# Shared feed-forward of a mixture-of-experts layer in pieces of 512 tokens, placed among the steps of the last tiles and of the experts

### What is the reference?

```python
    x = _layernorm(x + _L0_attn_ref(x, W_qkv, W_o), axis=-1)            # 16 heads of 16, causal, rotary
    x = _layernorm(x + _L0_xattn_ref(x, ctx_2048, itok, ...), axis=-1)  # 16 heads, latent keys, windowed
    x = _layernorm(x + _L0_ffn_ref(x, ...), axis=-1)

def _L0_ffn_ref(hidden_states, gate_w, w_gate, w_up, w_down, sw_gate, sw_up, sw_down):
    E, K, I, IS, CAP = 16, 4, 176, 352, 128
    x = hidden_states.reshape(-1, h)                 # 2048 x 256
    scores = jax.nn.softmax(x @ gate_w.T, axis=-1)
    topk_w, topk_i = jax.lax.top_k(scores, K)        # 4 of 16 experts, weights normalised
    ...                                              # first CAP tokens of each expert: buf, wbuf
    xg = xpad[buf]
    gact = jax.nn.silu(jnp.einsum('ech,ehi->eci', xg, w_gate))
    mid = gact * jnp.einsum('ech,ehi->eci', xg, w_up)
    eout = jnp.einsum('eci,eih->ech', mid, w_down) * wbuf[..., None]
    y = jnp.zeros((T + 1, h), x.dtype).at[buf.reshape(-1)].add(eout.reshape(-1, h))[:T]
    shared = jax.nn.silu(x @ sw_gate) * (x @ sw_up) @ sw_down
    return (y + shared).reshape(b, s, h)
```

### What does the change do?

The shared feed-forward leaves the fifth stage. Each tile's transposed input is copied by DMA to a buffer of all 2048 tokens (x2T_all). Four units of 512 tokens run as f_gate, f_upper (three blocks of 128 hidden columns each, the weights padded from 352 to 384 columns, hidden dimension on the partitions; the middle is not transposed) and f_out (by 128 tokens). They stand in every engine's queue among the steps of the last tiles and of the experts. Their results stay on chip (y_shared) and are added in the closing part; the second DRAM buffer starts from a store of zeros for each tile. Weights of eight experts are loaded into a ring (six places of their own, two in buffers of self attention), the slots into a ring of eight, expert results into four buffers instead of two. First and last steps of all queues are written out in an order of their own, and the order inside the loop and the assignment of PSUM banks are new. The closing part reads the first DRAM buffer when its adds are done, without waiting for those of the second.

```diff
+SB = (SI + P - 1) // P
...
-D_RING = 4
+EW_OWN = 6
+EW_RING = 8
+EX_RING = 8
+F_TOK = 512
+F_TILES = F_TOK // P
+F_UNITS = NTOK // F_TOK
...
+        e_out = sb("e_out", [P, 4, CM])
...
+        fin_in = (cut((score_b, prob_b)), cut((x2T_all,)))
+        y_shared = [t[:, :] for t in (qk_cos, qk_sin, qk_rot, qk_sq)] + cut((prob_a,))
...
+            def keep_input(t):
+                eng.wait_ge(c_xT, t + 1)
+                eng.dma_start(x2T_all[:, :, bass.ds(t * P, P)], x2T[:, :, :]).then_inc(x2T_kept, 16)
+            def store_rows(t):
+                eng.wait_ge(c_row_x, t + 1)
+                eng.dma_start(y_dram[0][bass.ds(t * P, P), :], row[:, 0:CM]).then_inc(row_out_s, 16)
+                eng.dma_start(y_dram[1][bass.ds(t * P, P), :], empty_row[:, 0:CM]).then_inc(y_out_s, 16)
...
+            load_seg(0)
+            load_x(0)
+            load_rest()
+            load_xT(1)
+            load_ctx(0)
+            load_xT(2)
...
+            with eng.Fori(5, 16) as i:
+                load_xT(i)
+                load_x(i - 1)
+                load_ctx(i - 1)
+                swap_latents(i - 2)
+                load_seg(i - 1)
+                keep_input(i - 4)
+                store_rows(i - 4)
...
+            eng.wait_ge(f_down, TILES)
+            for n, y_in in enumerate((y0_in, y1_in)):
                 eng.wait_ge(d_added[n], 16 * E // 2)
+                yv = y_dram[n][0:NTOK, :].rearrange(tokens, p=P, j=FJ)
+                for g in range(FG):
+                    eng.dma_start(fin_in[n][g].rearrange("p (j c) -> p j c", c=CM), yv[g]).then_inc(y_in[g], 16)
...
-            def c_up(t, half):
-                eng.wait_ge(c_xT, t + 1)
-                if half == 1:
-                    if not isinstance(t, int) or t < TILES - 3:
-                        eng.wait_ge(a_v, t + 4)
-                for c in range(CC):
-                    mm = eng.matmul(bk_up[half][:, 0:2 * SH], x2T[:, c, :], wsh[:, c, 2 * SH * half:2 * SH * (half + 1)],
-                                    start=c == 0, stop=c == CC - 1)
-                mm.then_inc(c_gu_psum, 1)
...
-            def c_turn_mid(t):
-                eng.wait_ge(c_mid, 2 * t + 2)
-                if not isinstance(t, int) or t < TILES - 2:
-                    eng.wait_ge(b_rot, 2 * t + 6)
-                for c in range(3):
-                    n = min(P, SI - P * c)
-                    mm = turn(bk_mt[0:n, P * c:P * c + P], sh_mid[:, P * c:P * c + n])
-                mm.then_inc(c_midT_psum, 1)
-            def c_out(t):
-                eng.wait_ge(c_midT, t + 1)
-                for c in range(3):
-                    n = min(P, SI - P * c)
-                    mm = eng.matmul(bk_co[:, 0:CM], sh_midT[0:n, c, :], wshd[0:n, c, :], start=c == 0, stop=c == 2)
-                mm.then_inc(c_down, 1)
...
+            def f_gate(k):
+                unit, b = divmod(k, SB)
+                eng.wait_ge(x2T_kept, 16 * F_TILES * (unit + 1))
+                for c in range(CC):
+                    mm = eng.matmul(bk_fg[k % 2][:, :], wsh[:, c, P * b:P * b + P],
+                                    x2T_all[:, c, F_TOK * unit:F_TOK * (unit + 1)], start=c == 0, stop=c == CC - 1)
+                mm.then_inc(f_gate_psum, 1)
...
+            def f_upper(k):
...
+            def f_out(j):
+                unit, r = divmod(j, F_TILES)
+                eng.wait_ge(f_mid, SB * (unit + 1))
+                for b in range(SB):
+                    mm = eng.matmul(bk_fd[j % 2][:, 0:CM], sh_mid[:, b, P * r:P * r + P], wshd[:, b, :],
+                                    start=b == 0, stop=b == SB - 1)
+                mm.then_inc(f_down, 1)
...
+            a_project(0)
+            a_project_v(0)
+            eng.wait_ge(chain_a_rope, 1)
+            multiply_wqk()
+            eng.wait_ge(wqk_sb, 2)
+            a_project(1)
+            a_turn(0)
+            multiply_wvo(0)
+            eng.wait_ge(wvo_sb, 1)
+            a_scores(0, 0)
+            a_scores(0, 1)
...
+            with eng.Fori(5, 16) as i:
+                a_out(i - 2)
+                b_scores(i - 3)
+                b_out(i - 4, 0)
+                b_out(i - 4, 1)
+                a_turn(i - 1)
+                a_project(i)
+                a_scores(i - 1, 0)
+                a_scores(i - 1, 1)
+                a_scores(i - 1, 2)
+                a_scores(i - 1, 3)
+                b_input(i - 2)
+                c_turn(i - 4)
+                a_project_v(i)
+                b_latent(i - 2)
+                c_router(i - 4)
+                b_turn(i - 3, 0)
+                b_turn(i - 3, 1)
+                b_turn(i - 3, 2)
+                b_queries_rope(i - 2, 0)
+                b_queries_rope(i - 2, 1)
+                b_queries_latent(i - 2, 0)
+                a_values(i - 1)
+                b_values(i - 3, 0)
+                a_turn_raw(i - 1)
+                b_turn(i - 3, 3)
+                b_queries_latent(i - 2, 1)
+                c_ranks(i - 4)
+                a_turn_out(i - 1)
+                b_values(i - 3, 1)
...
+            b_out(14, 0)
+            b_out(14, 1)
+            eng.wait_ge(b_score, 62)
+            f_gate(0)
+            f_upper(0)
+            c_ranks(13)
+            f_upper(1)
+            eng.wait_ge(b_score, 63)
+            f_gate(1)
+            eng.wait_ge(c_slot, 14)
+            b_turn(15, 0)
+            eng.wait_ge(f_mid, 1)
+            f_gate(2)
+            f_upper(2)
+            c_turn(14)
+            eng.wait_ge(f_mid, 2)
+            b_turn(15, 1)
...
+            f_gate(7)
+            f_upper(7)
+            eng.wait_ge(f_mid, 7)
+            f_gate(8)
+            d_turn(0)
+            f_upper(8)
+            d_gate_up(0)
+            eng.wait_ge(f_mid, 8)
+            f_gate(9)
+            d_turn(1)
+            d_turn(2)
+            f_out(8)
+            eng.wait_ge(d_xT, 2)
+            d_turn(3)
+            eng.wait_ge(d_xT, 3)
+            d_turn_mid(0)
+            d_gate_up(1)
+            eng.wait_ge(f_y, 9)
...
+            d_project(14)
+            d_project(15)
+            eng.wait_ge(d_out, 15)
+            f_out(14)
+            eng.wait_ge(f_y, 14)
+            f_out(15)
...
+            def f_middle(k):
+                unit, b = divmod(k, SB)
+                eng.wait_ge(f_exp, k + 1)
+                eng.wait_ge(f_up_psum, k + 1)
+                at(eng, f_mid, k)
+                then = link(eng, chain_f_mid, k)
+                then(eng.scalar_tensor_tensor(sh_act[:, :], sh_exp[:, k % 2, :], 1.0, bk_fg[k % 2][:, :],
                                               ALU.add, ALU.mult))
+                at(eng, f_down, F_TILES * unit)
+                eng.scalar_tensor_tensor(sh_mid[:, b, :], sh_act[:, :], 0.5, bk_fu[k % 2][:, :],
+                                         ALU.mult, ALU.mult).then_inc(f_mid, 1)
...
+            def f_result(j):
+                eng.wait_ge(f_down, j + 1)
+                if j < TILES // 2:
+                    eng.wait_ge(a_qk, TILES)
+                else:
+                    eng.wait_ge(a_av, TILES)
+                eng.activation(y_shared[j // FJ][:, CM * (j % FJ):CM * (j % FJ) + CM], bk_fd[j % 2][:, 0:CM],
+                               ACT.Copy).then_inc(f_y, 1)
...
+            def d_result(e):
+                eng.wait_ge(d_down, e + 1)
+                if e >= 4:
+                    eng.wait_ge(d_added[e % 2], 16 * (e // 2 - 1))
+                eng.tensor_scalar(e_out[:, e % 4, :], bk_do[e % 2][:, 0:CM], ex[:, e % EX_RING, CM + e:CM + e + 1],
+                                  None, ALU.mult).then_inc(d_out, 1)
...
-                eng.wait_ge(yl_in[g], 32)
+                eng.wait_ge(y0_in[g], 16)
+                if g == 0:
+                    eng.wait_ge(f_y, TILES)
+                fin = fin_in[0][g]
+                eng.tensor_tensor(fin, fin, y_shared[g], ALU.add).then_inc(e_sum, 1)
+            for g in range(FG):
+                eng.wait_ge(y1_in[g], 16)
...
```

More of the change, by code:

```diff
@@ new lines, in _ @@
+            load_seg(15)
+            load_down(0)
+            load_gate_up(1)
+            swap_latents(15)
+            load_down(1)
+            load_gate_up(2)
+            store_rows(13)
+            load_gate_up(3)
+            load_gate_up(4)
+            load_gate_up(5)
+            load_gate_up(6)
+            keep_input(14)
+            load_down(2)
+            store_rows(14)
+            store_rows(15)
+            load_slots(0)
+            load_slots(1)
+            load_slots(2)
@@ new lines, in _ @@
+            load_down(3)
+            load_down(4)
+            keep_input(15)
+            load_slots(3)
+            load_down(5)
+            load_slots(4)
+            load_slots(5)
+            load_slots(6)
+            load_down(6)
+            load_slots(7)
+            load_gate_up(7)
+            load_slots(8)
+            load_gate_up(8)
+            load_down(7)
+            load_down(8)
+            load_down(9)
+            load_down(10)
+            load_slots(9)
```

(446 more changed lines are left out.)

1039 lines of the change are left out of this document (552 added, 487 removed).

### What does the profiler show before the change?

How to read it: one execution, slowest core, us unless ns; L and a number is a source line. 1 busy time by engine, 2 the same in 40 slices (tenths; PEclk the granted TensorE clock), 3 DMA queues, 4 the chain that set the end, 5 groups by cost and what they waited for, 6 DMA issues and landing times.

```text
span 621.8 us, 17047 instructions
## 1 busy us (share of the span) xinstructions
PE 539.2 (87%) x5536; PEld 419.9 (68%) x5536; DVE 403.9 (65%) x1549; ACT 320.2 (51%) x1047; POOL 322.8 (52%) x390
## 2 busy tenths in 40 slices
PE   4769899999999999999999999999999884969500
PEld 2437587878787887969787878788796752646300
DVE  2214768787878787787878787878758742323343
ACT  1314737566665657384857566665737441313114
POOL 1715444657474746566665747474733323234444
PEclk9769999999999999999999999999999986889855
DMA  9880031021110101010101010000000001789474
GB/s 261 254 186 15 22 103 40 28 59 46 38 57 21 47 21 36 21 36 17 41 17 38 17 30 24 22 25 21 18 24 20 14 9 33 214 202 230 74 238 184
DMA packets 54160, 43.60 MB, mean 70 GB/s; under 512 B 16390, under 2 KB 49650, under 8 KB 54128
## 3 DMA queue, kind: packets, MB, share of 16 engines
q1 hardware_dynamic: 44320, 35.12, 19.5%
q0 software_dynamic: 5376, 4.36, 4.0%
q10 hardware_dynamic: 4432, 3.72, 2.2%
HBM read 28.98 MB, written 19.83 MB: 79 GB/s over the span
## 4 chain that ended last, share of the span: by engine, by line
PE 71%; DMA 10%; SPq 5%; DVE 4%; issue 3%; POOL 3%; ACT 2%; POOLq 0%; ACTq 0%; DVEq 0%
PE bank L536 10%; PE bank L666 10%; PE bank L689 9%; DMA y_dram<-e_out,etok 7%; PE bank L715 6%; PE bank L639 5%; PE bank L680 5%; PE bank L649 5%; PE bank L543 4%; PE bank L740 3%; PE bank L574 3%; PE bank L606 2%; PE bank L584 2%; PE bank L548 2%; PE bank L628 2%
## 5 line engine op out<-in xcount | busy, mean ns | idle before, releaser
L952 ACT ACTIVATE prob_b<-score_b,negmax_b 128x128 f32<-128x128 f32 x256 | 98.8, 395 | 0.4 <-DVE negmax_b L1218 0.4
L1422 POOL TENSOR_TENSOR qk_rs<-qk_ms,minus_half 128x16 f32<-128x16 f32 x32 | 93.4, 2919 | 2.7
L1460 POOL TENSOR_SCALAR_AFFINE_SELECT prob_a<-prob_a 128x512 f32<-128x512 f32 x64 | 45.4, 742 | 80.7 <-ACT prob_a L914 80.7
L1482 POOL DMA_INDIRECT slots_dram<-row,slot_no x64 | 68.7, 1073 | 24.9 <-issue 18.3
L1218 DVE CUSTOM_DVE_ANT_0 score_b<-bank,mask_b 128x128 f32<-128x128 f32 x256 | 56.5, 286 | 27.6 <-PE bank L666 22.3
L689 PE MATMUL bank<-wvo,att_bT 128*128 128x256 f32 x256 | 62.0, 386 | 0.0
L689 PEld LDWEIGHTS bank<-wvo,att_bT 128*128 128x128 f32 x256 | 46.1, 190 | 7.6 <-ACT att_bT L965 0.8
L952 ACT ACTIVATION_READ_ACCUMULATOR prob_b<-score_b,negmax_b 128x1 f32 x256 | 50.1, 196 | 0.0
L1520 POOL DMA_INDIRECT y_dram<-e_out,etok x16 | 24.7, 1544 | 42.5 <-DVE e_out L1393 40.3
L715 PE MATMUL bank<-wsh,x2T 128*128 128x352 f32 x128 | 46.1, 486 | 0.1
L1228 DVE TENSOR_TENSOR prob_b<-prob_b,rec_b 128x512 f32<-128x512 f32 x64 | 44.3, 692 | 2.2
(11 more groups left out here) (166 smaller groups left out, 1276.4 us busy)
## 6 DMA issues: line engine op xcount, KB each, us to landing
ew<-in_ew SPq DMA_DIRECT2D x16, 352.0 KB, 5.0
ewd<-in_ewd ACTq DMA_DIRECT2D x16, 176.0 KB
slots_dram<-ex SPq DMA_DIRECT2D x16, 136.5 KB, 3.9
ex<-slots_dram SPq DMA_DIRECT2D x16, 136.5 KB, 3.3
xT<-in_xT SPq DMA_DIRECT2D x16, 128.0 KB, 2.1
x_in<-in_x SPq DMA_DIRECT2D x16, 128.0 KB, 2.1
ctxT<-in_ctxT SPq DMA_DIRECT2D x16, 128.0 KB, 2.3
y_dram<-row SPq DMA_DIRECT2D x16, 128.0 KB, 1.7
```

Source lines behind the costliest of these rows:

```text
L952: ins = eng.activation(prob_b[:, h, :], score_b[:, h, :], ACT.Exp, bias=negmax_b[:, h:h + 1], scale=-1.0, accum_out=den_b[:, h:h + 1])
L1422: eng.tensor_tensor(out, eps_tile, minus_half[:, 0:n], ALU.pow).then_inc(done_s, 1)
L1460: eng.affine_select(out=pj, in_=pj, compare_op=ALU.is_ge, fill=zero, base=0, pattern=[[0, 4], [1, P]], channel_multiplier=-1).then_inc(a_m ...
L1482: eng.indirect_dma_start(out=slots_dram[:, :], out_offset=bass.IndirectOffsetOnAxis(ap=slot_no[:, k:k + 1], axis=0), in_=row[:, :], in_off ...
```

### What were the times without the change?

| | before |
|---|---|
| median of 3 runs (lowest to highest) | 620.04 us (617.36 to 623.05) |
| the profiled execution: time / span | 623.58 / 621.8 us |
| TensorE matmul (PE) busy | 539.2 us, 87% |
| VectorE (DVE) busy | 403.9 us, 65% |
| ScalarE (ACT) busy | 320.2 us, 51% |
| GpSimd (POOL) busy | 322.8 us, 52% |
| DMA, mean over the span | 70 GB/s |
| chain that ended last, by engine | PE 71%, DMA 10%, SP's queue 5%, DVE 4% |

### What did the forecast say?

The prediction took TensorE to set the loop's pace, busy 358.02 of 360 us. From 620 us it took 55 for the loop, added 28 for the tail and took off 15: 578 us, 8 in 10 within 558 to 600.

### Did it help?

Change in run time: -2.9%.

The changed kernel takes 603.62 us (median of 4 runs, 602.11 to 605.7) against 621.41 us before: a ratio of 0.9714 with a 95% interval of 0.9672 to 0.9755. That is 17.8 us faster; the forecast was 578 us, 42 faster, with a range of 558 to 600.

The account below looks back on a forecast made before the run.

Parts of the forecast that it names:

- TensorE fills the loop; take 4.5 us of work out and a tile takes 24.5 us.: Tile loop: without the shared feed-forward a tile falls from 28.7 to 24.5 us, a gain of 55 us over 13 tiles.
- The new order at the start is worth zero.: Start of the kernel: the new order of first steps was priced at zero.
- The tail grows by 28 us of work and gets 15 back.: Tail: moved work adds 25 to 30 us; earlier weights, four output buffers and earlier closing reads return about 15.
- 71 us of work: Tail: shared feed-forward matmuls of 16 tiles, all moved behind the last score steps, about 71 us, at most a few less.
- 37 us of idle time: Tail, 480 to 580 us: TensorE idle time into which some 37 us of the moved work was to fit.
- At worst the loop stays at 28 us a tile and the tail grows by 28: 639 us.: Rival: VectorE's order and reused banks hold the loop, gaining only 9 us; tail grows 28. Chance of slower 0.03.

### Why the forecast had the direction right and the size wrong

**Main cause of the outcome.** From the score step of tile 2 to that of tile 15 the kernel takes 321.5 us instead of 372.7, 51 us less, through two things that are worth little apart. A pass of the loop took 28.97 us. Taking the shared feed-forward out with the old order kept makes a pass 27.93 us and the kernel 610.1 us, 11.2 less than its 621.4. The new order with 3.5 us of TensorE work put back into each pass, about what the shared feed-forward had cost there (3.4 by TensorE's busy shares), makes a pass 28.56 us. Only with both does a pass take 25.06 us. Of the 51 us, the tail (from the score step of tile 15 to the end) takes back 21.8 and the start (up to that of tile 2) 11.6, and 17.8 us are left. The forecast of 578 us missed by 25.6: 11.6 at the start, 8.8 in the tail, 3.8 in the loop, and 1.4 by which the median of the kernel before now lies higher.

**"TensorE fills the loop; take 4.5 us of work out and a tile takes 24.5 us."** The number came out (24.7 measured, a gain of 51 for 55), but the reason was only half of it, and that the new order supplied the other half was luck. Being busy 358 of 360 us showed that TensorE was one limit, not that the next one was far away. In the old order it was at 27.9 us. There TensorE waits for a copy that ScalarE makes only behind eight exponentials, for the rows that follow from it, and for VectorE's maxima. While the shared feed-forward filled TensorE these waits left almost no trace: its listed waits from 120 to 480 us were 0.7, 0.7 and 0.5 us. With it out, the three largest waits are 12.6, 9.9 and 5.5 us. In the new order, in which the copy stands ahead of the exponentials, the trace lists no wait of TensorE from 120 to 400 us; which of the moved steps does it was not tried one by one. The forecast gave the order no part in the gain. In the Trainium skill, "Perfetto Trace Analysis", section "Optimization Strategy", the way to work is to find the gaps on the limiting engine and what ends them. Here the trace before had 1.9 us of such gaps in that list, and the ones that mattered appeared only when the work was gone.

**"The new order at the start is worth zero."** This step failed and cost 11.6 us; no reason was given for the zero. Three lines of the diff show it: the input of tile 1 is asked for behind the block of weight loads, behind a load that the queue waits for (7.18 us) and behind eighteen stores. TensorE stood idle 24.5 us for it. With that one load put ahead of the block the kernel took 594.5 us, 9.1 less, and the score step of tile 2 came 9.6 us earlier. The remaining 2 us of the start were not traced.

**"The tail grows by 28 us of work and gets 15 back."** This step failed too. The tail grew by 21.8 us instead of 13, and both terms were wrong, in opposite directions. The 28 does not follow from its own terms either: 71 us of work, or a few less, minus 37 us of idle time are 34, or a few less, and not 25 to 30. The work cost less. With the shared feed-forward left out of the changed kernel the tail is 15.0 us shorter (the kernel 11.6 by the medians), for 62 us of matmuls; left out of the kernel before, which still did that of its last tiles there, the tail is 5.0 us shorter. So the moved work adds about 10 us, not 28: most of it did ride in waits. The granted clock in the tail was 0.89 with the pieces and 0.73 without, and their cost at an equal clock was not measured. The same section of the Trainium skill says that regimes with different limits may gain by being interleaved; the 62 us of matmuls for 15.0 us of tail agree.

But on balance nothing came back: with the shared feed-forward left out of both kernels the tail is 140.9 us in the new one and 129.1 in the old, 11.8 longer where 15 shorter was forecast. The stretch of the adds, which weights fetched early, four output buffers and more slots should have shortened, fell from 56.3 to 47.7 us without the pieces, but only to 54.5 with them. Reading the first buffer early gained nothing. The last two adds were issued 1.9 us apart, the reads of the first buffer began at 571.18 us, those of the second waited behind them, and eight more sums of 0.69 us stood in front of the statistics; the closing grew by 6.2 us. And the time from the last score step to the last send into the experts' slots grew by 15.0 us, 6.8 of them through the shared pieces. The other 8.2 stand between the scores and the values of tile 15, where the new order puts the output matmuls and the ranks of tile 14: without the pieces this part takes 24.05 us, against 12.9 before, and the rest up to the last send is 3 us shorter. What each of these steps costs is open; neither that order nor that of the closing reads was tried another way.

**"At worst the loop stays at 28 us a tile and the tail grows by 28: 639 us."** For the change as made this didn't come. Its loop half describes what either half of the change gives alone (27.93 and 28.56 us a pass). The new kernel with 3.5 us of work put back into each pass took 639.0 us, but that the number is the same is chance: against the kernel before, its start is 10.6 us longer, the way from tile 2 to tile 15 14.0 shorter, and its tail 20.1 longer.

### What carries over to other kernels?

An engine that is busy 99% of a loop hides the next limit: before pricing work that leaves, ask which waits for the other engines are left, or time the loop with that work left out. A new instruction order and the removal of work can each be worth little and much together, so price them together. And read the queue of loads line by line at both ends of a kernel: what stands behind a wait or a row of small stores comes late, whatever it is.

### What did the runs show of the hardware that was not expected?

Matmuls run a second time in a loop that TensorE fills cost their length in the chain of waits: 1.72 + 1.79 = 3.51 us expected, 28.56 - 25.06 = 3.50 measured. The sums of busy time by group come out higher, as a matmul's listed time overlaps the next one's: the shared pieces sum to 22.8 + 22.5 + 22.5 = 67.8 us by group, but 24 x 1.72 + 16 x 1.30 = 62.1 us in the chain.

Taking TensorE work out of a stretch can slow the work that is left. Without the shared pieces TensorE stood idle 4.08 and 2.09 us early in the tail, the granted clock from 460 to 480 us was 0.66, and the four router matmuls of tile 14 took 1.04 us; with the pieces the clock there was 1.00 and the same four took 0.52 us.
